# A gated cross-attention and MLP block: key projections ahead in idle banks, MLP chunks in a ring of three banks, statistics of interleaved pairs, and a new order of the steps

## The edit

- Keys: `kpT` and `xn` become buffers for the whole batch, and all nine key projections go round the banks H0, Q, H1, H2, ahead of the first hidden chunk.
- MLP: the hidden chunks go round three banks (H0 to H2), the fourth is now Q and takes the transposed quantised x; the last group's first two chunks use banks A and S and its output uses T. Each chunk, its output product and the base of the output are steps with a place of their own in the order.
- Statistics: one `bn_stats` reads two tiles interleaved, and its even and odd halves are the two tiles' statistics; `bn_aggr` is gone.
- Fold: three operations from PSUM in place of four.
- Scores, maxima, exponentials, transposed probabilities, attention product and residual go by pairs of tiles, and the two normalisations by single tiles, with a new share between GpSimd and DVE. `DUE` is new throughout.
- Filler products: 25 in place of 30 at the start, and 27, 2, 3 and 1 at four later places. One of the fills of `h16` moves from DVE to GpSimd; GpSimd's are now later in its order.

```diff
-ROOTS = [((1, 0),), ((1, 1),), ((1, 2),), ((1, 3),), ((1, 4),), ((1, 5),), ((2, 0),), ((1, 6),), ((2, 1),), ((2, 2),), ((1, 7),), ((2, 3),), ((2, 4),), ((1, 8),), ((2, 5),), ((2, 6),), ((2, 7),), ((2, 8),)]
-XN_ON_POOL = [2, 3, 4, 4, 4, 4, 3, 2, 2]
-XQ_ON_POOL = [2, 3, 4, 4, 4, 4, 4, 4, 1]
-RELU_ON_ACT = [3, 4, 3, 3, 2, 3, 3, 3, 3]
-HBYTES_DVE = 2
-OPENING = 30
-FILLERS = []
+HBYTES_DVE = 1
+ROOTS = [((1, 0),), ((1, 1),), ((1, 2),), ((2, 0),), ((2, 1),), ((1, 3),), ((2, 2),), ((1, 4),), ((2, 3),), ((1,
+    5),), ((2, 4),), ((1, 6),), ((2, 5),), ((1, 7),), ((2, 6),), ((1, 8),), ((2, 7),), ((2, 8),)]
+XN = 'PVVPVPVVPPVPVPVPVVPVVPVPVVPVPVVP'
+XQ = 'VPPVVPVPVPVVPVPPPVPVVPVPPVVPVPVP'
+RELU = ['VAAA', 'AVAA', 'AAAA', 'VVAA', 'AAAA', 'VVAA', 'AAAA', 'AVVA', 'AVAA']
+KEYS_IN_H = 9
+MLP_BANKS = 3
+XQ_BANK = 'Q'
+OPENING = 25
+FILLERS = [27, 2, 3, 1]
...
+    fold_mm1=[10],
+    keep_warm0=[15],
+    transpose_x=[20, 80, 130, 300, 380, 640, 790, 1020, 1170],
+    fold_mm2=[30],
+    spread_gates=[40],
+    keep_warm1=[45],
+    project_keys=[50, 60, 90, 150, 220, 250, 280, 290, 310],
+    scores=[70, 100, 110, 180, 190, 340, 350, 430, 440, 690, 700, 820, 830, 1070, 1080, 1210],
+    transpose_probs=[120, 160, 170, 230, 240, 390, 420, 570, 590, 750, 770, 900, 930, 1160, 1180, 1300],
+    keep_warm2=[135],
+    attend=[140, 200, 210, 260, 270, 450, 460, 610, 620, 800, 810, 970, 980, 1220, 1230, 1340],
+    keep_warm3=[175],
+    transpose_xq=[320, 400, 490, 680, 840, 1040, 1200, 1400, 1460],
+    fold_base=[330],
+    hidden0=[360, 500, 650, 780, 960, 1090, 1260, 1420, 1500],
+    hidden1=[370, 550, 660, 890, 990, 1110, 1280, 1430, 1510],
+    hidden2=[410, 560, 730, 910, 1010, 1190, 1330, 1450, 1520],
+    out_base=[470, 600, 760, 940, 1100, 1240, 1360, 1440, 1560],
+    hidden3=[480, 580, 740, 920, 1060, 1250, 1350, 1470, 1550],
+    mlp_out2=[510, 670, 880, 1050, 1150, 1320, 1370, 1530, 1590],
+    mlp_out1=[520, 720, 860, 1000, 1140, 1290, 1410, 1490, 1580],
+    mlp_out0=[530, 630, 850, 950, 1130, 1270, 1380, 1480, 1570],
+    mlp_out3=[540, 710, 870, 1030, 1120, 1310, 1390, 1540, 1600],
...
-        xn = ring("xn", [P, N])
+        xn = sb("xn", [P, B * D])
+        kpT = sb("kpT", [D, B * K])
...
+        KEY_BANKS = [bank_H[0], bank_Q if MLP_BANKS < C else bank_H[3], bank_H[1], bank_H[2]]
...
+        def hidden_ps(c, g):
+            bank = (bank_A, bank_S)[c] if g == LAST and c < 2 else bank_H[turn(c, g) % MLP_BANKS]
+            return bank[:, 0:TILES[g] * D]
+
+        def out_ps(g):
+            return (bank_O if g < LAST else bank_T)[:, 0:TILES[g] * D]
...
+            def layer_stats(norm, g, st, nm, scale, st_done, ve_done):
+                for p in range(FIRST[g], FIRST[g + 1]):
+                    nc.vector.bn_stats(st[:, 6 * p:6 * p + 6], x_pair(p)).then_inc(st_done, 1)
+                dve.wait_ge(st_done, FIRST[g + 1])
+                lo, hi = 3 * START[g], 3 * START[g + 1]
+                nc.vector.tensor_scalar(ve[:, root_cols(norm, g)], st[:, lo + 2:hi:3], scale ** -2 / D, EPS * scale ** -2,
+                                        ALU.mult, ALU.add).then_inc(ve_done, 1)
+                nc.vector.tensor_scalar(nm[:, of(g, 1)], st[:, lo + 1:hi:3], -1.0, None, ALU.mult).then_inc(ve_done, 1)
...
             def fold_cp1():
...
+                nc.vector.tensor_scalar(Wc[:, :], bank_H[1][:, 0:D], 1.0 / D, 0.0, ALU.mult, ALU.add,
+                                        accum_out=Wc_sum[:, :]).then_inc(wc_up, 1)
+                nc.vector.tensor_scalar(bc[:, :], bank_H[1][:, D:D + 1], b2_sb, 1.0 / D, ALU.add, ALU.mult).then_inc(bc_up, 1)
+                dve.wait_ge(wc_up, 1)
+                dve.wait_ge(bc_up, 1)
+                nc.vector.tensor_scalar(Wc2[:, :], bank_H[1][:, 0:D], Wc_sum[:, 0:1], bc[:, 0:1], ALU.subtract,
+                                        ALU.add).then_inc(wc2_up, 1)
```

More of the change, by code:

```diff
@@ new lines @@
+    copy_probsT=[100, 140, 180, 310, 390, 490, 560, 680, 740],
+    scale_weights=[200],
+    copy_xqT=[250, 320, 400, 460, 530, 620, 700, 780, 800],
+    copy_base=[300],
+    relu2=[330, 410, 520, 570, 630, 690, 750, 0, 830],
+    relu1=[340, 0, 440, 0, 600, 0, 770, 0, 0],
+    relu3=[360, 420, 510, 580, 640, 720, 760, 810, 840],
+    relu0=[0, 370, 450, 0, 590, 0, 730, 790, 820],
+    stats1=[10, 40, 80, 100, 180, 250, 340, 450, 710],
+    fold_cp1=[20],
+    normalise_dve=[0, 30, 60, 0, 70, 0, 110, 120, 0, 0, 310, 0, 320, 0, 380, 0, 390, 400, 0, 580, 590, 0, 670, 0, 680, 700, 0, 830, 0, 840, 920, 0],
@@ L111, in flamingo_gated_block @@
     SM_SCALE = float(D) ** -0.5
[L113 to L116, removed]
+    PAIRS = B // 2
+    GROUP = [g for g in range(G) for _ in range(TILES[g] // 2)]
+    FIRST = [START[g] // 2 for g in range(G + 1)]
+    HALF = [p - FIRST[GROUP[p]] for p in range(PAIRS)]
     with ExitStack() as es:
@@ L126, in sem, with ring @@
             return es.enter_context(nc.semaphore(name))
-        def ring(name, shape, dt=F32):
-            return [sb(f"{name}_{i}", shape, dt) for i in range(RING)]
+        RING = 4
+        def ring(name, shape, dt=F32, n=RING):
+            return [sb(f"{name}_{i}", shape, dt) for i in range(n)]
         feed_sb = sb("feed_sb", list(feed.shape))
@@ L147, in fed, with x_of, x_pair, v_of @@
             return feed_sb[:, lo + first:(hi if size is None else lo + first + size)]
[L149 to L153, removed]
+        def x_of(t):
+            g = GROUP[t // 2]
+            return fed(f"x{g}", (t - START[g]) * D, D)
+        def x_pair(p):
+            g = GROUP[p]
+            return fed(f"x{g}", HALF[p] * 2 * D, 2 * D).rearrange("p (t d) -> p d t", t=2)
+        def v_of(t):
+            g = GROUP[t // 2]
+            return fed(f"v{g}", (t - START[g]) * D, D)[0:K, :]
         ap_sb, mask_sb, mp_sb = fed("a"), fed("m"), fed("w")
@@ L259, in root_cols, with root_of, wait_tile, wait_tiles @@
             return slice(at, at + TILES[g]) if j is None else slice(at + j, at + j + 1)
+        def root_of(norm, t):
+            g = GROUP[t // 2]
+            return rs[:, root_cols(norm, g, t - START[g])]
         def wait_root(engine, norm, g):
             engine.wait_ge(rs_done, batch_of[norm, g] + 1)
[L264 to L278, removed]
+        def wait_tile(engine, share, t, by_pool, by_dve):
+            engine.wait_ge(by_pool if share[t] == "P" else by_dve, share[:t + 1].count(share[t]))
+        def wait_tiles(engine, share, first, last, by_pool, by_dve):
+            if "P" in share[first:last]:
+                engine.wait_ge(by_pool, share[:last].count("P"))
+            if "V" in share[first:last]:
+                engine.wait_ge(by_dve, share[:last].count("V"))
+        def tile(t):
+            j = t - START[GROUP[t // 2]]
             return slice(j * D, (j + 1) * D)
[L281 to L284, removed]
+        def of(g, n=D):
+            return slice(START[g] * n, START[g + 1] * n)
         def cols(g, n=D):
@@ L340, in roots, with normalise_pool, quantise_pool @@
                                         ALU.pow).then_inc(rs_done, 1)
[L342 to L345, removed]
-                for j in range(XN_POOL[g]):
-                    nc.gpsimd.tensor_scalar(xn[g % RING][:, tile(j)], x_of(g, j), nm1[:, of(g, j, 1)],
-                                            rs[:, root_cols(1, g, j)], ALU.add, ALU.mult).then_inc(xn_pool, 1)
-            def quantise_pool(g):
-                if g == 0:
+            def normalise_pool(t):
+                wait_root(pool, 1, GROUP[t // 2])
+                nc.gpsimd.tensor_scalar(xn[:, t * D:(t + 1) * D], x_of(t), nm1[:, t:t + 1], root_of(1, t),
+                                        ALU.add, ALU.mult).then_inc(xn_pool, 1)
+            def quantise_pool(t):
+                g = GROUP[t // 2]
+                if t == XQ.index("P"):
                     pool.wait_ge(bytes_up, RING + HBYTES_DVE)
@@ L355, in quantise_pool @@
                     pool.wait_ge(xqT_ready, g - RING + 1)
-                for j in range(XQ_POOL[g]):
-                    nc.gpsimd.tensor_scalar(low_byte(xq16[g % RING], tile(j)), x_of(g, j), nm2[:, of(g, j, 1)],
-                                            rs[:, root_cols(2, g, j)], ALU.add, ALU.mult).then_inc(xq_pool, 1)
+                nc.gpsimd.tensor_scalar(low_byte(xq16[g % RING], tile(t)), x_of(t), nm2[:, t:t + 1],
+                                        root_of(2, t), ALU.add, ALU.mult).then_inc(xq_pool, 1)
             def widen_weights():
@@ L403, in project_keys @@
                 if g == 0:
-                    pe.wait_ge(fold_cp, 5)
-                else:
-                    pe.wait_ge(xT_out, g)
+                    pe.wait_ge(mk_up, 1)
+                if g >= KEYS_IN_H:
+                    wait_bank_T()
+                    in_T.append((kp_out, g + 1))
+                elif g >= C:
+                    pe.wait_ge(kp_out, g - C + 1)
+                elif bank_of_keys(g) is bank_H[1]:
+                    pe.wait_ge(wk_up, 1)
```

(148 more changed lines are left out.)

284 lines of the change are left out of this document (120 added, 164 removed).

## What the kernel has to compute

```python
def xattn(q, k, v, mask):                    # q = layernorm(x), k = v = ctx
    qp = (q @ W1.T + b1) @ W2.T + b2
    kp = (k @ W1.T + b1) @ W2.T + b2
    return softmax(qp @ kp.T / sqrt(128) + mask) @ v

def fixed_quant(x, width, frac):
    return clip(round(x * 2**frac), -2**(width-1), 2**(width-1) - 1) / 2**frac

def quantized_linear(x, w, b):               # inputs (8,4), weights and biases (8,6)
    return fixed_quant(x, 8, 4) @ fixed_quant(w, 8, 6).T + fixed_quant(b, 8, 6)

def ffn(x):
    h = relu(fixed_quant(quantized_linear(x, w1, b1), 8, 4))
    return quantized_linear(h, w2, b2)

x = x + tanh(g_xattn) * xattn(layernorm(x), ctx, ctx, mask)
y = x + tanh(g_ffn) * ffn(layernorm(x))
```

## Where the time went without the edit

| | before |
|---|---|
| median of three runs | 68.0 us (67.57 to 68.1) |
| time of the profiled execution | 67.57 us |
| its span | 65.7 us |
| TensorE (PE) busy | 58.2 us, 89% |
| VectorE (DVE) busy | 55.5 us, 84% |
| ScalarE (ACT) busy | 49.7 us, 76% |
| GpSimd (POOL) busy | 46.6 us, 71% |
| chain that ended last | PE 71%, ACT 12%, DVE 9% |
| HBM | 6.88 MB read, by about 20 us; 2.10 MB written |

### Profiler output for the unedited kernel

The page is one execution under the profiler, slowest core; times in us unless marked ns, Lnnn a source line. Parts: engine busy times, 40 slices in busy tenths (PEclk is TensorE's granted clock), DMA queues, the critical chain, the costliest instruction groups (busy, mean ns, idle before and its releaser), DMA issues.

```text
span 65.7 us, 1707 instructions
## 1 busy us (share of the span) xinstructions
PE 58.2 (89%) x481; PEld 44.5 (68%) x481; DVE 55.5 (84%) x307; ACT 49.7 (76%) x137; POOL 46.6 (71%) x95
## 2 busy tenths in 40 slices
PE   4991899698899999999999999999999989999730
PEld 4980666285479687985889498798697668465510
DVE  4899870939999999999999999999999997995620
ACT  0900534896896999999999999999997982979600
POOL 5958799669998969989975964969914989360000
PEclk9999856999999999999999999999999999999999
DMA  0999999999992000002000021030004004134042
GB/s 0 241 245 359 397 408 406 423 418 421 407 398 84 0 0 0 5 0 85 5 0 0 10 94 66 0 145 15 0 0 160 15 0 160 46 113 157 12 160 80
DMA packets 3467, 9.09 MB, mean 138 GB/s; under 512 B 385, under 2 KB 1026, under 8 KB 3458
## 3 DMA queue, kind: packets, MB, share of 16 engines
q1 hardware_dynamic: 3312, 8.85, 35.9%
q10 hardware_dynamic: 146, 0.13, 0.6%
HBM read 6.88 MB, written 2.10 MB: 137 GB/s over the span
## 4 chain that ended last, share of the span: by engine, by line
PE 71%; ACT 12%; DVE 9%; issue 2%; POOL 2%; DVEq 0%
PE bank_O L487 13%; PE bank_A L446 11%; PE bank_S L430 10%; PE bank_T L408 8%; PE bank_H L472 8%; PE bank_T L421 6%; PE bank_A L439 5%; PE bank_O L482 4%; ACT pr L554 4%; PE bank_H L461 3%; DVE h L595 3%; ACT h L581 2%; DVE y_sb L699 2%; PE bank_H L408 2%; DVE xq L593 2%
## 5 line engine op out<-in xcount | busy, mean ns | idle before, releaser
L339 POOL TENSOR_TENSOR rs<-ve,half 128x4 f32<-128x4 f32 (+1 forms) x18 | 17.0, 944 | 10.0 <-DVE nm L606 9.6
L581 ACT ACTIVATE h<-bank_H,fb_q 128x512 int8<-128x512 f32 (+1 forms) x27 | 16.3, 639 | 2.7 <-PE bank_H L472 2.7
L599 DVE BATCH_NORM_STATS2 st<-feed_sb 128x6 f32<-128x128 f32 x64 | 13.9, 276 | 0.1
L357 POOL TENSOR_SCALAR xq<-feed_sb,nm,rs 128x128 int8<-128x128 f32 x30 | 13.2, 456 | 0.6 <-POOL rs L339 0.2
L554 ACT ACTIVATE pr<-sc,mn 128x120 f32<-128x120 f32 x32 | 12.2, 386 | 0.8 <-DVE mn L651 0.6
L347 POOL TENSOR_SCALAR xn<-feed_sb,nm,rs 128x128 f32<-128x128 f32 x28 | 12.4, 457 | 0.3
L430 PEld LDWEIGHTS bank_S<-kpT,xaT 128*128 128x128 f32 x64 | 8.6, 200 | 2.4 <-issue 1.7
L651 DVE CUSTOM_DVE_ANT_0 sc<-bank_S,mask_neg 128x120 f32<-128x120 f32 x32 | 7.1, 276 | 3.0 <-PE bank_S L430 2.9
L430 PE MATMUL bank_S<-kpT,xaT 128*128 128x120 f32 x64 | 9.1, 285 | 0.2 <-issue 0.2
L446 PE MATMUL bank_A<-feed_sb,prT 120*128 120x128 f32 x64 | 9.1, 281 | 0.2 <-ACT prT L563 0.2
L663 DVE SCALAR_TENSOR_TENSOR feed_sb<-bank_A,rec,feed_sb 128x128 f32<-128x128 f32 x32 | 9.0, 342 | 0.1
(11 more groups left out here) (73 smaller groups left out, 84.8 us busy)
## 6 DMA issues: line engine op xcount, KB each, us to landing
feed_sb<-in_feed SPq DMA_DIRECT2D x3, 752.0 KB, 9.7
out_y<-y_sb SPq DMA_DIRECT2D x7, 256.0 KB, 2.0
feed_sb<-in_feed SPq DMA_DIRECT2D x2, 496.0 KB, 9.4
feed_sb<-in_feed SPq DMA_DIRECT2D x1, 624.0 KB, 12.0
feed_sb<-in_feed SPq DMA_DIRECT2D x1, 514.0 KB, 6.7
feed_sb<-in_feed SPq DMA_DIRECT2D x2, 256.0 KB, 4.6
feed_sb<-in_feed SPq DMA_DIRECT2D x1, 512.0 KB, 8.4
feed_sb<-in_feed SPq DMA_DIRECT2D x1, 504.0 KB, 13.5
```

The source lines that it names most:

```text
L339: nc.gpsimd.tensor_tensor(rs[:, cols], ve[:, cols], half[:, 0:cols.stop - cols.start], ALU.pow).then_inc(rs_done, 1)
L357: nc.gpsimd.tensor_scalar(low_byte(xq16[g % RING], tile(j)), x_of(g, j), nm2[:, of(g, j, 1)], rs[:, root_cols(2, g, j)], ALU.add, ALU.mult ...
L581: nc.scalar.activation(low_byte(h16[g % RING], hcols(c, g)), bank_H[c][:, cols(g)], ACT.Relu, bias=fb1_q[:, c:c + 1]).then_inc(h_act[c], 1)
L599: nc.vector.bn_stats(st[:, START[g] + j, :], x_of(g, j)).then_inc(st_done, 1)
```

## On the chip

Slower: a run takes 4.3% more time than it did.

| | before | changed |
|---|---|---|
| median of 12 runs | 67.77 us (66.36 to 68.11) | 69.94 us (69.39 to 72.71) |
| ratio | | 1.0429, 95% interval 1.0367 to 1.0491 |
| span of the profiled execution | 65.7 us | 67.1 us (time 69.53 us) |
| PE / DVE / ACT / POOL busy | 58.2 / 55.5 / 49.7 / 46.6 us | 59.8 / 56.9 / 50.9 / 36.2 us |
| PE and DVE busy from 20 to 50 us | 29.99 and 29.38 us | 27.43 and 27.42 us |

Some executions of the changed kernel (72.2 to 72.7 us) and of most other kernels here lie above their lowest by one to four us; ratios leave such executions out, so they differ from the quotient of the medians.

What follows compares the result with a forecast made beforehand. TensorE, and nearly DVE, were taken to bound the middle, leaving gains to head and tail: -1.5 - 0.4 - 0.9 - 1.5 + 0.9 = -3.4 us, so 64.6 us, range 62.4 to 67.2 us.

Steps and rivals of the forecast that it cites:

- keys projected ahead can fill that: 0.9 us: Head: key projections moved ahead fill TensorE's idle 0.94 us between 7 and 15 us and a little after; -0.9 us.
- The premise behind it: Middle, 20 to about 50 us: TensorE busy without a break, DVE nearly so; gains lie only in head and tail.
- The clock: Head: 27 new filler products hold TensorE's clock at full through about 3.4 us formerly at half clock; -1.5 us.
- earlier statistics: Head: a 0.91 us byte fill leaves DVE's queue ahead of the first statistics, and 0.23 us of aggregation goes; -0.4 us.
- The tail: End: single chunks and other banks for the last group hide most of two 0.70 us ReLUs and a 0.76 us output step; -1.5 us.
- What the share costs: 28 more small TensorE products and about 28 more normalisation tiles on DVE, with more step changes; together +0.9 us.
- The way to slower that was named: Middle: DVE or the three-bank ring becomes the limit, 0.6 us more in seven groups, giving 68.8 us; slower overall, chance 0.10.

## Review

### Why the prediction was wrong

**The main cause.** The kernel loses in the middle, where TensorE's busy time from 20 to 50 us fell from 29.99 to 27.43 us, by its new banks and order, the key projections put ahead among them, and not by its small parts. With every small part of the change, but the old order and the old hidden and key banks, the kernel took 67.44 us, 1.0055 times the time before (0.9991 to 1.0119). With only the keys of groups 4 to 8 projected ahead added to that, it took 69.97 us, 1.0298 times the time before (1.0212 to 1.0384), and TensorE was busy for 27.52 us of the middle where it had been for 29.48: the keys ahead cost 1.6 us by the ratios, 2.5 us by the medians. With the ring of three added as well it took 72.55 us, 1.0765 times the time before, another 2.6 to 3.2 us. Together that is more than the 4.3 points that the changed kernel loses in its own order. How its loss divides between keys, ring and order is not shown: the one run that took the keys out of its own order, by putting them late into the bank of the transposed x, brought new waits and took 79.14 us. What points to the keys there is its trace. The chain that ended last goes from the load of the keys of group 7, which ends at 21.17 us, through their projection and the fourth group's scores to the normalised x of group 4, for which TensorE waited 1.13 us, its longest wait in the middle; and no wait of TensorE is for a ReLU, where the ring and the keys ahead in the old order made it wait 1.3 us for ScalarE's.

**The step that failed: "keys projected ahead can fill that: 0.9 us".** They did fill TensorE's gaps of the head, 0.94 us from 7 to 15 us before and 0.01 now. But a projection feeds nothing that DVE or ScalarE can do soon, except ScalarE's copy of it, and the steps behind it wait, also for the load of its keys. In the changed kernel the fourth group's scores start 1.7 us later than before, although the first group's start 2.1 us earlier. With the keys ahead alone, in the old order, DVE stood still for 2.10 us before its first ReLU. The term had the wrong sign: -0.9 us forecast, +1.6 to +2.5 measured in the old order.

**The premise behind it.** The prediction read that TensorE was busy without a break from 20 to 50 us, and DVE nearly so, and concluded that only head and tail could change. A stretch that is full on two engines has nothing to win from a new order, and can lose: each engine finds its operands in time there only as long as the order lets it. DVE, 29.38 of 30 us busy there, had no room to make up for a wait. The sum had no term for such waits, although it named the ring and DVE as the strongest way to a longer time. The Trainium skill, PSUM — Partial Sum Buffer, section Engine vs sequencer instructions, says that ScalarE's, VectorE's and GpSimd's queues are strictly first in, first out; the trace agrees: the normalisations at 27.69 us stood behind the ReLU that waited 2.10 us.

**The clock: right.** Forecast was that fillers in TensorE's idle microsecond (5 to 6 us) would hold it, for 1.5 us, and that earlier statistics would give 0.4 us. The granted clock is 1.00 throughout; with the paired statistics but without these fillers it still was 0.83 on average from 5 to 15 us. The Trainium skill, TensorE: Matmul & The Clock Gate, section What's actually happening, knows two levels, half and full; the rows of the kernel before agree, with 0.50 and 1.00. The first statistics start 0.5 us earlier. The first scores come at 8.18 and not 10.28 us, 2.1 us for 1.9 forecast; with all small parts in the old order they come at 8.82 us, so 1.5 us of it is these terms and the fold, and the rest is the new order. This gain did not reach the end. In the changed kernel the fourth group's scores follow the load of the keys, whatever the head gained. With all small parts in the old order the fourth group's scores came 1.3 us earlier than in the kernel before, the last group's 0.6 us earlier, and the span was 65.2 us, before 65.7. There DVE also stood still for some 2.5 us while GpSimd filled `h16`; what the gain would be without that was not measured.

**The tail: right in direction, too large.** That single chunks and other banks for the last group would hide two ReLUs and an output step was put at 1.5 us; TensorE's idle time from 50 us to its last product fell from 0.96 to 0.57 us. Around each of the two ReLUs of 0.70 us (56 to 58 and 58 to 60 us in the kernel before) TensorE was idle for 0.14 us, so taking their lengths as the gain counted too much.

**What the share costs: fits, but not shown.** More tiles for DVE and the fillers were put at 0.9 us together. The kernel before took 67.06 us with the paired statistics (65.67 to 68.2) and 68.01 us with the new share as well (66.65 to 68.8): 0.9 us between the medians, within their spread. What the fillers cost was not measured.

**The way to slower that was named** was DVE or the ring of three as the limit of the middle, 68.8 us. It named the right stretch, and in the old order the ring does cost 2.6 to 3.2 us on top of the keys ahead. But DVE did not become the limit (27.42 us busy there, 29.38 before), and the keys ahead, which cost as well, were counted as a gain. With the ring of three in the old order and DVE's ReLU on the first chunk the kernel took 78.6 us, with TensorE waiting 6.3 us for DVE's ReLUs.

### What to carry to other kernels

Work that is ready early is not free to do early: ask what stands behind it in the queue, and which other full engine waits for that; moving five key projections ahead cost 1.6 to 2.5 us, and the load of their keys came onto the chain. When a change brings small parts, new buffers and a new order together, run the parts in the old order first: here that showed the small parts to cost nothing in sum and the banks to cost 5.1 us in that order. The Trainium skill, Perfetto Trace Analysis, section Matmul Optimizations, advises to use all eight PSUM banks for more parallelism; these runs show that which work is put into a free bank, and when, matters more than that it is used.

### What the runs showed of the hardware

- GpSimd's root took 0.7 us for 2 columns and 1.0 us for 4, and one normalised tile 0.45 us, where DVE took 0.34 us for one. A share given back to GpSimd took 5.6 us from DVE's busy time and added 5 us to the kernel's time.
- One `bn_stats` over two interleaved tiles took 0.42 us in place of two of 0.28 us: 12.4 us busy for all where there were 13.9, and the 6.3 us of `bn_aggr` are gone.
- A long wait takes the clock too: with the ring of three in the old order and DVE's ReLU on the first chunk TensorE waited once for 2.18 us and was busy for 2.78 us from 55 to 60 us, and its granted clock from 60 to 65 us was 0.50. In the changed kernel, whose longest wait in the middle is 1.13 us, it stayed at 1.00.
- DVE can stand still while GpSimd fills: in the five traces of the old order with new parts and of the keys put late, operations of DVE that had started at 10.7 to 12.2 us ended only with GpSimd's three fills of 2.73 us in all, one of 0.17 us after 2.64 us. In the changed kernel's trace the same fills ran at 11.51 us beside DVE's work, and no operation of DVE was stretched. What decides between the two was not tested.
- Order and banks, with the same arithmetic, moved this kernel between 67.44 and 79.14 us.
